# The conditioning product placed block by block between the down products

## What was changed

In steps that have both, the conditioning no longer stands ahead of the transpose. Its two waits stand ahead of the down product's own waits, and its two blocks stand ahead of the fourth and the seventh of the eleven down products. The other steps keep the old order.

```diff
+        WEAVE_AT = (3, 6)
...
                 for k in range(KD):
-                    last = pe.matmul(ps_h[:, 0:D], zT[:, t.q, k, :, :].rearrange("p b n -> p (b n)"), w2c_sb[:, k, :],
-                                     start=(k == 0), stop=(k == KD - 1))
-                last.then_inc(h_ready, 1)
+                    condition_block(t, k)
+
+            def condition_block(t, k):
+                block = pe.matmul(ps_h[:, 0:D], zT[:, t.q, k, :, :].rearrange("p b n -> p (b n)"), w2c_sb[:, k, :],
+                                  start=(k == 0), stop=(k == KD - 1))
+                if k == KD - 1:
+                    block.then_inc(h_ready, 1)
...
-            def down(t):
+            def down(t, woven=None):
...
                 for n, (k, w) in enumerate(parts):
+                    if woven is not None and n in WEAVE_AT:
+                        condition_block(woven, WEAVE_AT.index(n))
...
-                if cond.live:
+                down_tile = s.ahead(-DOWN_BEHIND)
+                weave = cond.live and down_tile.live
+                if cond.live and not weave:
                     condition(cond)
...
-                if s.ahead(-DOWN_BEHIND).live:
-                    down(s.ahead(-DOWN_BEHIND))
+                if weave:
+                    done(pe, zT_ready, cond)
+                    done(pe, hb_ready, cond.ahead(-1))
+                if down_tile.live:
+                    down(down_tile, cond if weave else None)
```

## The program it belongs to

```python
# x: (128, 32, 256), cond_1024: (128, 128); 4096 tokens in all
q_emb = relu(cond_1024 @ W3 + b3)
v = (32 * x + sum(x, axis=1, keepdims=True)) * q_emb[:, None, :]
h = relu(v @ W2 + b2)                      # "conditioning": 256 -> 256
xq = quant(h)                              # s = 127/max|h| a token; round(h*s)/s
x1, x3 = split(xq @ w13.T)                 # "up": 256 -> 2 x 704
gated = square(relu(x1)) * x3
iq = quant(rmsnorm(gated, norm_w, 1e-5))
out = x + iq @ w2.T                        # "down": 704 -> 256
```

## Where the time went without the edit

| what | value |
|---|---|
| median of 3 runs | 175.74 us (175.43 to 176.81) |
| profiled execution, its own time | 176.45 us, span 174.6 us |
| busy, share of the span | PE 96%, PEld 88%, DVE 84%, ACT 79%, POOL 66% |
| TensorE's waits, longest from 24 to 160 us | 0.9 us for VectorE's `squares`, 0.5 for `xqT`, 0.3 for `y`, once each |
| ScalarE's wait for the transpose of the hidden row, 60 to 140 us | 7.6 us in 15 waits |

### Its profile

How to read it: one execution, slowest core, us unless ns; L and a number is a source line. 1 busy time by engine, 2 the same in 40 slices (tenths; PEclk the granted TensorE clock), 3 DMA queues, 4 the chain that set the end, 5 groups by cost and what they waited for, 6 DMA issues and landing times. The chain is left out here.

```text
span 174.6 us, 4154 instructions
## 1 busy us (share of the span) xinstructions
PE 166.9 (96%) x1055; PEld 153.0 (88%) x1055; DVE 146.4 (84%) x343; ACT 138.5 (79%) x268; POOL 116.0 (66%) x234
## 2 busy tenths in 40 slices
PE   7999987999999999999999999999999999999873
PEld 3578876999989999999999999999999999999663
DVE  2677998989689999998889988888889888778971
ACT  2278978888689888889888888888988888898840
POOL 1569975988748887777775868676766766334340
PEclk9999999999999999999999999999999999999998
DMA  4992210234334334333433344333333322333432
GB/s 145 333 384 77 64 32 0 42 97 116 107 96 113 87 92 108 104 96 102 113 110 93 113 113 113 104 77 100 88 107 111 92 83 83 83 83 87 106 100 90
DMA packets 26638, 18.52 MB, mean 106 GB/s; under 512 B 13314, under 2 KB 25475, under 8 KB 26627
## 3 DMA queue, kind: packets, MB, share of 16 engines
q1 hardware_dynamic: 26626, 18.40, 36.4%
HBM read 11.44 MB, written 4.19 MB: 90 GB/s over the span
## 5 line engine op out<-in xcount | busy, mean ns | idle before, releaser
L502 PE MATMUL ps_x<-w_hi,xqT 128*128 128x352 f32 x256 | 82.7, 326 | 0.7 <-ACT xqT L611 0.7
L502 PE MATMUL ps_x<-w_lo,xqT 128*128 128x352 f32 x256 | 82.0, 322 | 0.0
L502 PEld LDWEIGHTS ps_x<-w_hi,xqT 128*128 128x128 f32 x256 | 48.1, 188 | 2.0 <-ACT xqT L611 1.6
L502 PEld LDWEIGHTS ps_x<-w_lo,xqT 128*128 128x128 f32 x256 | 48.1, 188 | 0.0
L546 PE MATMUL ps_out<-w_hi,iqT 128*128 128x256 f32 x180 | 46.6, 296 | 1.0 <-DVE y L807 0.8
L447 POOL TENSOR_TENSOR powers<-squares,exponents 128x3 f32<-128x3 f32 x32 | 27.8, 870 | 17.9 <-DVE squares L720 15.7
L546 PEld LDWEIGHTS ps_out<-w_hi,iqT 128*128 128x128 f32 x180 | 34.0, 189 | 4.6 <-issue 1.4
L546 PE MATMUL ps_out<-w_lo,iqT 128*128 128x256 f32 x150 | 37.0, 282 | 0.0
L707 DVE SCALAR_TENSOR_TENSOR g<-ps_x,squares,rr 128x704 f32<-128x704 f32 x31 | 29.4, 949 | 7.0 <-ACT rr L660 6.7
L788 DVE SCALAR_TENSOR_TENSOR gq<-g,powers,normw_rows 128x512 int8<-128x512 f32 x64 | 33.0, 556 | 2.5 <-POOL powers L447 2.1
L484 PE MATMUL ps_h<-w2c_sb,zT 128*128 128x256 f32 x128 | 34.2, 391 | 0.9 <-DVE squares L759 0.9
(11 more groups left out here) (79 smaller groups left out, 176.5 us busy)
## 6 DMA issues: line engine op xcount, KB each, us to landing
x_res<-x SPq DMA_DIRECT2D x32, 128.0 KB, 2.2
out<-y SPq DMA_DIRECT2D x32, 128.0 KB, 2.0
xT<-x_turned SPq DMA_DIRECT2D x31, 128.0 KB, 2.2
w_raw<-w SPq DMA_DIRECT2D x4, 352.0 KB, 6.4
w_raw<-w SPq DMA_DIRECT2D x2, 384.0 KB, 6.4
turned<-gq SPq DMA_TRANSPOSE x28, 2.3
normw_rows<-norm_w SPq DMA_DIRECT2D x1, 352.0 KB, 6.5
head_sb<-head SPq DMA_DIRECT2D x1, 321.0 KB, 3.0
```

The costliest lines, as they stand in the source:

```text
L502: last = pe.matmul(ps[:, bank, 0:HB], xqT[:, t.j, k, :], w[:, part, bank, k, :], start=(n == 0), stop=(n == len(parts) - 1))
```

## Measured

The edit cost 0.60% of the run time.

| | kernel before | changed kernel |
|---|---|---|
| median | 176.69 us (175.43 to 178.26) | 177.36 us (176.44 to 178.48) |
| ratio, 95% interval | | 1.0060 (1.0036 to 1.0085) |
| profiled execution, its own time | 176.45 us, span 174.6 us | 176.77 us, span 175.0 us |

Both medians are of 15 executions. The change made the kernel slower by 0.6%, about 1.06 us (0.006 x 176.69).

What follows compares the result with a forecast made beforehand. TensorE was taken to set the time, busy throughout from 80 to 120 us; the same products in a new order gave a steady step of 4.85 us, gain 0, so 175.5 us was predicted, range 174.2 to 177.3.

Steps and rivals of the forecast that it cites:

- the last steps, which stood in the sum at nothing: End of the kernel: the prediction's sum covered a steady step and gave the last steps no time of their own.
- gain 0: Steady step on TensorE: 4.85 - 0.87 + 2 x 0.435 = 4.85 us, so no time gained.
- the ends: Ends of TensorE's busy stretch: time could fall if one of the few waits there goes away; no size given.
- ScalarE's earlier transpose: Steady part: ScalarE, waiting about 0.5 us a step, gets the transpose earlier, but nothing on TensorE waits for that.
- The rival in the prediction: Four new conditioning/down-product switches a step cost 30 ns or more each: about 3 us, some 179 us; slower by over 1%, chance 0.17.
- The emptying of the down product's bank: First down product: VectorE empties its bank at 86.76, the product would start at about 87.15, so 0.4 us are left.
- The conditioning ended: Steady step: conditioning ends some 0.75 us later, at about 88.8, ahead of VectorE's read at 90.23.
- The few tenths that the first steps might save: First woven steps: ScalarE's getting the transpose earlier may save a few tenths of a microsecond.

Runs made afterwards that it cites:

- woven, again: The changed kernel once more, unaltered, for a second profile; 177.61 us, ratio 1.0078 (1.0044 to 1.0113) against the kernel before.

## Afterwards

### Why the prediction was wrong

It said 175.5 us, no change, with a range of 174.2 to 177.3. Measured were 177.36 us and 1.0060 of the kernel before (1.0036 to 1.0085). Of the 1.86 us between the two times, 0.95 us are the kernel before itself, which took 176.69 us in fifteen executions and 175.74 in the three that the prediction started from; the change's own part is 0.67 us by the medians and 1.06 by the ratio. Against the kernel before the change stayed within 1%, as was held likeliest (0.68), but not for the reason given: a loss that the prediction left out was small enough.

**The main cause: a transpose by DMA that lands late in the last steps, where nothing has slack.** In the changed kernel the DMA transpose of tile 27's gated row, issued at 152.38 us, landed 3.8 us later in place of 2.3. ScalarE waited 1.05 us for it, VectorE 1.37 us for ScalarE, TensorE 0.59 us for VectorE's `y`, and step 30 took 4.77 us in place of 4.00. From step 29 to the end it is 23.2 us against 22.2. Of eleven profiles of the two kernels and their variants, all five that have the new order in all of its 26 steps and leave tile 27's transpose to the DMA show it or that of tile 28 late, and take 125.4 to 125.9 us from step 8 to the end; the six others show none late in the last steps, and take 123.9 to 124.5 us. With the new order in steps 3 to 25 alone the late landing went away and the ratio fell to 1.0018 (0.9988 to 1.0048). Timed beside it on one chip, 12 executions each, the changed kernel took 177.61 us and this one 176.66. With the last four DMA transposes made by TensorE, the new order in all steps, step 30 took 4.15 us and the ratio was 1.0023 (0.9993 to 1.0053).

**Step that failed: the last steps, which stood in the sum at nothing.** The prediction added up a steady step, gain 0, and let the ends count only as waits that might go away. It said that nothing on TensorE waits for ScalarE's earlier transpose "in the steady part", and that held. The steps behind the last conditioning, 4.0 us each, with ScalarE, VectorE and TensorE close behind one another, were left out without a reason; there the change lost 1.0 us. It did not move the transpose that lands late: in every profile that makes it by DMA, tile 27's is issued 0.63 to 0.65 us after step 29 starts. What moved is the last load of instructions on queue 8. It begins some 5.2 us after that start in the four profiles that keep the old order up to step 25, and 2.3 to 2.9 us after it in the four in which tile 27 is late. The old order has a late transpose too, in another place: in step 7, in three of those four profiles (5.36, 5.27 and 5.09 us, against 4.85).

**Step that was mis-sized: "gain 0" in a steady step.** It is a loss of 13 ns: 4860.0 against 4846.6 ns. From the starts of steps 9 and 29, 20 steps take 97.19 us against 96.93, so 0.3 us, and that is about what the profile with the new order in steps 3 to 25 alone shows from step 8 to the end (124.3 us against 124.0). By the trace's start times, 8 ns of the 13 lie between the transpose and the second down product (39.6 + 200.0 ns against 28.3 + 203.3) and 8 in the sixteen up products (2570.4 against 2562.5), with some 3 ns given back elsewhere. Putting the conditioning's two waits back ahead of the transpose left the step at 4.860 us, so it is not the row of waits there. Why the up products take 0.5 ns more each was not found.

**What held.** The rival in the prediction, 30 ns or more for each new switch between conditioning and down products, is not there: a block and the down product behind it take 551 ns, as two passes of 215.7 ns and a down product of 120 do. The emptying of the down product's bank held up nothing in the steady part; with ScalarE earlier VectorE was earlier too, and 1.0 us was left (85.31 to 86.32 us) where 0.4 was forecast. The conditioning ended some 0.8 us later, a little more than the 0.75 forecast, and held up nothing either. The few tenths that the first steps might save do not show: steps 3 to 7 take 25.2 to 26.3 us in the four profiles that keep the old order there, and 25.5 to 26.3 in the seven that have the new one.

**What stays open.** How often the late landing comes in executions without a profile: with 20 small products more on TensorE the new order was timed at 1.0016 (0.9986 to 1.0046), though its profile, of an execution at 177.57 us, shows it. That the time lost between the variants is the late landing rests on one profile of each. And neither what makes the landing late is shown, nor why the new order moves the load of instructions. Every one of the eight late transposes in eleven profiles has an instruction load of 16,384 bytes on queue 8 beginning between 0.2 us before its last packet ended and 0.5 us after (at 154.07 us for packets that ran from 153.56 to 154.18), and all seven loads that began from 0.2 us before to 0.3 us after a transpose's last packet went with a late landing. But an attempt to shift the last load, by moving TensorE's instructions, left it where it was, and of the seven that began 0.38 to 0.48 us after a last packet six did no harm.

### What to carry to other kernels

A reorder on the engine that sets the time, with no product taken out, can still move the time: look at the last steps, where the work runs out and a late DMA landing is waited for at once, before calling the sum zero. Here a single late landing cost more (0.77 us in its step) than 13 ns in each of 20 steps (0.3 us), so compare two profiles by stretches, and ask whether a lone difference comes again in a second profile. Where a DMA's landing stands on the path of the last steps, the same work on an engine may be steadier: with four transposes moved to TensorE, step 30 of the new order took 4.15 us in place of 4.77 and 5.04, though the timed ratios, 1.0023 (0.9993 to 1.0053) and 1.0060 (1.0036 to 1.0085), overlap.

### What the runs showed of the hardware that was not expected

A DMA transpose of this kernel lands 0.49 us after its last packet (median); eight of 300 landed 2.0 to 2.5 us after it, and all others within 0.9 us. These are the eight late ones, by the trace's packets and landings; the last column is the load of instructions on queue 8. In the first column "old" is the order of the kernel before and "woven" that of the change, in all its steps or in those named; "two on TensorE" makes the last two DMA transposes on TensorE, "waits moved" has the conditioning's waits ahead of the transpose, and "20 products more" adds 20 small products to TensorE behind its second warm-up.

```
order, variant            packets of the transpose   landing   load begins
old                        43.02 to  43.64 us         45.92      43.60
woven in 26 to 28          42.62 to  43.24            45.45      43.20
old, 20 products more      43.73 to  44.34            46.36      44.25
woven (the change)        153.56 to 154.18           156.21     154.07
woven, again              154.19 to 154.82           157.12     155.06
woven, 20 products more   153.92 to 154.54           157.01     154.43
woven, waits moved        158.66 to 159.28           161.33     159.10
woven, two on TensorE     154.00 to 154.62           157.16     155.10
```

The Trainium skill, page "Runtime: NRT & Kernel Launch", section "Instruction fetch mechanics", says that instructions are streamed in blocks of 16 KiB over a DMA queue that the engine's sequencer drives, at a cost that is mostly hidden. The packets of 16,384 bytes on queue 8 agree with that; whether these eight landings are a cost of them no run here shows.

GpSimd's addition to `zT` took 0.62 us in a steady step of the kernel before and 1.36 us in one of the changed kernel, where it began at 85.28, just behind VectorE's operation of line 734 at 85.23. In the step that follows it began first, at 90.03, and took 0.61 us, and VectorE's operation, begun at 90.31, took 1.09 us in place of 0.94.

```profile
85.28 1.36 POOL L417 TENSOR_TENSOR zT<-zT,total_q 128x256 f32<-128x256 f32 x1
```

The Trainium skill, page "SBUF — State Buffer", section "SBUF: two separate sides", says that VectorE and GpSimd share a pair of ports, and that whichever of a VectorE operation with two SBUF inputs and a GpSimd operation that reads SBUF starts first holds them to its end. These two steps agree in that the one that began second was lengthened, by 0.74 and by 0.15 us; that it stood still to the end of the first they do not show, as VectorE's operation met the last 0.33 us of GpSimd's and lost 0.15. It cost nothing here, as no engine waited for `zT` in the steady part.
